# A ten-stage fp32 network on one core: the barrier behind each stage's semaphore clears, attention's row maxima 42 units ahead instead of 48, and deeper rings in attention's close

## The chip, the cores and the metric

The kernel runs on one core of one Trainium2 chip. The metric is the device time of one execution in microseconds (us). A core has five engines with queues of their own: TensorE (PE, its weight loads PEld), VectorE (DVE), ScalarE (ACT), GpSimd (POOL) and SyncE (SP), which here starts nearly every DMA.

## The reference

The input x is 8 sequences of 1024 tokens of 256 numbers. Four layers follow one another, each with a layer norm over the residual sum:

```
x = _layernorm(x + attention(x))        # 16 heads of 16, softmax over 1024 keys, then x @ proj_w.T + proj_b
x = _layernorm(x + ffn(x))              # two layers of windowed attention and a gated feed-forward
x = _layernorm(x + ttt(x))              # test-time training, a scan over minibatches of 16 tokens
x = _layernorm(x + lowrank(x))          # x @ W.T + b + (x @ V_r) @ C.T
```

The change touches the first line alone, and what stands between stages. Of attention's softmax it matters that exp is taken of scores less a maximum of each query's row, and that the division by the row's sum is done after the product with the values.

## The kernel before

Ten stages run one after another, each on all five engines: projection (`pj`), attention's core (`co`), attention's close (`cl`), then window attention and gated feed-forward twice (`wa0`, `gf0`, `wa1`, `gf1`), and the last three (`tp`, `ts`, `tc`). A stage's own DMAs and waits are written out by hand; each engine's program is a list of steps in which an operation with lag n works on the tile n steps back (`pipelined`). A stage loads its constants and first tiles while the one before it still runs: its predecessor's SP calls `constants` and `first` of the next stage.

**Between stages.** `Stage.close` leaves the stage's block (L53; its end is a barrier of all engines), has POOL drain and clear the stage's semaphores in ranges (L54), and then holds all engines at a second barrier until POOL has come to it (L55). The first instruction of the next stage on each engine stands behind both.

**Attention's core** (`attn_core`) has 32 tiles, a tile being one sequence and four of its 16 heads. The scores are computed twice. As rows (L466, two matmuls of 512 columns into one of two PSUM buffers `row_ps`) they serve only for the maxima: one reduce of DVE over 1024 keys for each (L581), 32 such units in a tile. From 32 maxima DVE makes the shift in five small operations (L589 to L599, "splits", each needing the one before it), PE turns it (L474), ACT copies it (L535, `co_shift_t`), and SP sends it in three DMAs into the rows of `q` (L407), so that the scores as columns (L483) come out with the maximum taken off. Of these ACT takes exp (L541), and PE multiplies with the values (L494). A tile has 16 turns of four column scores, two row scores and eight value matmuls; `unit` says for which tile the n-th row score and maximum of a tile's turns work. Before the first turn PE and DVE do the 32 units of tile 0 and HALF = 16 of tile 1; so the row maxima run 48 units ahead, and the n-th unit of tile t is of tile t + 1 for n < 16, of tile t + 2 behind that. The five splits stand ahead of the maxima n = 16 to 20, one at each; `invert` (a reciprocal, L612) stands at n = 22 and n = 30; the turn of the shift follows turn 11 (`TURN_SHIFT_AT`). DVE also copies the output (L606), and POOL spreads a tile's values once they have landed (L565).

**Attention's close** (`attn_close`) takes 16 steps of 512 rows. PE spreads the reciprocals over the heads' rows (share_out, L768) and projects (L777). DVE multiplies the heads by the reciprocals (divide, L833), adds x and bias (add, L840), takes the moments (L847 to L853) and the offset (L857). ACT writes the normed output (norm, L791), POOL adds the bias to x ahead of that (add_bias, L806) and takes the root (L811). Heads and reciprocals are in rings of two buffers, loaded by SP once their reader is done, x in a ring `xr` of two, and its sum with the bias in `xb`, also two. add(t) waits for norm(t - 2), in two halves; `offsets` of a tile stands one step behind its moments:

```
pipelined(ve, NC, [(divide, 0), (add, 1), (moments, 1), (offsets, 2)])
```

Of the kernel before, what the change touches and what calls it, by code (L numbers as in the profile page):

```python
# [11 lines left out]
ALU = mybir.AluOpType  # L12
# [3 lines left out]
P = 128  # L16
B, L, D = 8, 1024, 256
# [7 lines left out]
class Stage:  # L25
# [38 lines left out]
class Job:  # L64
# [8 lines left out]
    finish: Callable = nothing  # L73
    parts: int = 1

    def begin(self, eng):
        for part in range(self.parts):
            self.constants(eng, part)
# [194 lines left out]
def attn_core(nc, side, parts, values, ident, heads_out, recips_out):  # L273
# [6 lines left out]
    READS = EXPS + 1  # L280
    HALF = UNITS // 2
    TURN_SHIFT_AT = 11
    SHIFT_POS = 4 * TURN_SHIFT_AT + 4
# [5 lines left out]
    def unit(t, k, p, n):  # L289

        if n < HALF:
            return (t + 1, k + p, 1 - p, HALF + n) if not (isinstance(t, int) and t + 1 >= NI) else None
        return (t + 2, k + 1, p, n - HALF) if not (isinstance(t, int) and t + 2 >= NI) else None

# [86 lines left out]
    def run(before, after):  # L381
# [71 lines left out]
        def _(pe):  # L453
# [69 lines left out]
            turn_shift(0, 0, 0)  # L523
            for u in range(HALF):
                row_scores(1, 0, 1, u)
# [45 lines left out]
        def _(ve):  # L571
# [63 lines left out]
            for op in range(5):  # L635
                split_max(0, 0, op)
            for u in range(HALF):
                row_max(1, 1, u)
# [11 lines left out]
def attn_close(nc, side, x, heads, recips, proj_wT, proj_b_row, ident, x1):  # L650

    st = Stage(nc, "cl", side)
    w = st.sb("w", [P, DC, D])
# [4 lines left out]
    spread = st.sb("spread", [HA, HA, EA])  # L658
    h = [st.sb(f"h{i}", [P, DC, CH]) for i in range(2)]
    recip = [st.sb(f"recip{i}", [HA, CH]) for i in range(2)]  # L660
# [11 lines left out]
    set_ = st.sem("set")  # L672
    h_in = [st.sem(f"h_in{i}") for i in range(2)]
    x_in = [st.sem(f"x_in{i}") for i in range(2)]
    spread_done = st.sem("spread_done")
# [18 lines left out]

    def load_h(eng, t, k, p):
        for g in range(QUADS):
            eng.dma_start(recip[p][4 * g:4 * g + 4], recips[k, g, p].rearrange("(h r) f -> h (r f)", h=4)
                          ).then_inc(h_in[p], 16)
        eng.dma_start(h[p][:], heads[k].rearrange("(c r) n -> r c n", r=P)[:, :, p * CH:(p + 1) * CH]
                      ).then_inc(h_in[p], 16)  # L700

    def load_x(eng, t, p):
        eng.dma_start(xr[p][:], xc[t]).then_inc(x_in[p], 16)

    def constants(eng, part):
        eng.dma_start(w[:], proj_wT.rearrange("(c p) n -> p c n", p=P)).then_inc(const_in, 16)
        eng.dma_start(bias[:], proj_b_row.to_broadcast([P, D])).then_inc(const_in, 16)
        eng.dma_start(idf[:], ident).then_inc(const_in, 16)
        for t in range(2):
            load_x(eng, t, t)  # L710
        eng.wait_ge(set_, 2)
        eng.dma_start(x1[:, 0], zero[:]).then_inc(zeros_out, 16)

    def first(eng):
        for t in range(2):
            load_h(eng, t, 0, t)

# [4 lines left out]
    def run(before, after):  # L722
# [4 lines left out]
        @blk.sync  # L727
        def _(sp):
            def load(t, k, p):
                if t < 2:  # L730
                    if t == 1:
                        before.finish(sp)
                    return
                sp.wait_ge(hT_done, t * DC + DC)
                sp.wait_ge(share_mm, t * DC + DC)
                sp.sem_inc(passed, 1)
                load_h(sp, t, k, p)
                sp.wait_ge(xb_done, t + 1)
                sp.sem_inc(passed, 1)
                load_x(sp, t, p)  # L740

            def store(t, k, p):
                sp.wait_ge(normed, t * TPC + 3 * TPC)
                sp.sem_inc(passed, 1)
                sp.dma_start(x1[k, 1 + p * CH:1 + (p + 1) * CH].rearrange("(a r) c -> r a c", r=P), out[p][:]
                             ).then_inc(stored[p], 16)

            def prepare_next(t, k, p):
                if 2 <= t < 2 + after.parts:
                    after.constants(sp, t - 2)  # L750
                if t == NC - 1:
                    sp.wait_ge(zeros_out, 16)
                    after.first(sp)

            pipelined(sp, NC, [(load, 0), (prepare_next, 0), (store, 4)], peel=NC)

        @blk.tensor
        def _(pe):
# [5 lines left out]
            def share_out(t, k, p):  # L764
                pe.wait_ge(h_in[p], k * 80 + 80)
                for c in range(DC):
                    pe.wait_ge(hT_done, t * DC + c + 1)
                    pe.matmul(share_ps[p][c][:], spread[:, 8 * c:8 * c + 8].rearrange("h x e -> h (x e)"),  # L768
                              recip[p][:], start=True, stop=True).then_inc(share_mm, 1)

# [9 lines left out]

            pipelined(pe, NC, [(share_out, 0), (project, 1)])

        @blk.scalar
        def _(act):
            act.sem_inc(normed, 2 * TPC)

            def norm(t, k, p):
                act.wait_ge(offset_done, t + 1)
                act.wait_ge(stored[p], k * 16 + 16)
                for a in range(TPC):  # L790
                    act.activation(out[p][:, a], res[p][:, a], ACT.Identity, bias=offset[p][:, a:a + 1],  # L791
                                   scale=rstd[p][:, a:a + 1]).then_inc(normed, 1)

            pipelined(act, NC, [(norm, 2)])

        @blk.gpsimd
        def _(pool):
            pool.sem_inc(xb_done, 2)
            for p in range(2):
# [3 lines left out]
            def add_bias(t, k, p):  # L803
                pool.wait_ge(x_in[p], k * 16 + 16)
# [12 lines left out]

            pipelined(pool, NC, [(add_bias, 0), (root, 1), (clear_next, 0)])

        @blk.vector  # L820
        def _(ve):
# [6 lines left out]
            def divide(t, k, p):  # L828
                ve.wait_ge(h_in[p], k * 80 + 80)
                ve.wait_ge(y_mm, t * 2 + 2)  # L830
                for c in range(DC):
                    ve.wait_ge(share_mm, t * DC + c + 1 + 2 * DC)
                    ve.tensor_tensor(hT[p][:, c], h[p][:, c], share_ps[p][c][:], ALU.mult).then_inc(hT_done, 1)  # L833

            def add(t, k, p):
                ve.wait_ge(normed, t * TPC + TPC)
                for j in range(2):
                    ve.wait_ge(y_mm, t * 2 + j + 5)
                    ve.wait_ge(xb_done, t + 3)
                    ve.tensor_tensor(res[p][:, 2 * j:2 * j + 2], y_ps[p][j][:], xb[p][:, 2 * j:2 * j + 2], ALU.add  # L840
                                     ).then_inc(added, 1)
# [17 lines left out]

            pipelined(ve, NC, [(divide, 0), (add, 1), (moments, 1), (offsets, 2)])  # L860

# [1943 lines left out]
def model(nc, d, y):  # L2805
# [37 lines left out]

    before, job = Job(None, None), makers[0]("left")
    for n, make in enumerate(makers[1:] + [None]):
        after = make(("right", "left")[n % 2]) if make else Job(None, None)
        job.run(before, after)
        job.stage.close((before.stage.late if before.stage else []) + ([] if make else job.stage.late))
        before, job = job, after  # L2850
# [80 lines left out]
```

## Time and profile before

| | |
|---|---|
| three runs | 5777.32, 5778.8, 5782.92 us, median 5778.8 us |
| the profiled execution | 5777.33 us; its span, in which all stages lie, 5775.6 us |
| PE busy over the span | 96% (DVE 66%, ACT 55%, POOL 34%) |
| `pj`, 0 to 192 us | PE 170.7 us, DVE 147.1 us busy |
| `co`, 192 to 1722 us | its turns from 251 us on |
| `cl`, 1723 to 1836 us | PE 97.4 us, DVE 72.8 us busy of 113 us; mean granted TensorE clock 0.89 |
| waits in `cl` | PE for heads 4.3 us in six, the longest 1.2; DVE's add for ACT's norm 11.7 us in twelve |
| projections in `cl` | 16, mostly 3.7 us each; the first 5.2 us, and two later ones 5.4 us, with the granted clock at about 0.5 |
| `wa0`, 1836 to 2780 us; `wa1`, 3289 to 4231 us | PE 927.9 and 925.1 us busy |
| `gf0`, 2780 to 3289 us; `gf1`, 4231 to 4747 us | PE 497.6 and 499.3 us busy |
| `tp`, `ts`, `tc`, 4747 to 5776 us | PE 326.1, 357.1 and 246.0 us busy |

In the views a row `out<-in` names the tiles that an operation writes and reads, with its stage's prefix and without buffer numbers; `x8` is the number of instructions in a row, and in brackets stands how long the engine was idle ahead of it and who released it. PEq, DVEq, POOLq and SPq are the engines' sequencers, on which waits, semaphore instructions and DMA issues run.

### The profile page before, as it was taken

The page shows a single profiled execution, that of the slowest core. Times are in us where ns is not written, and L with a number is a line of the kernel's source. Part 1 is how long each engine was busy: PE and PEld are TensorE (multiplying, and loading weights), DVE is VectorE, ACT ScalarE, POOL GpSimd, SP SyncE. Part 2 cuts the span into 40 slices and gives each one's busy share as a digit, 9 for nine tenths or more (in the row PEclk, how much of TensorE's full clock was granted, in tenths as well). Part 3 has the DMA queues.
Part 4 walks back from the last instruction along what each step waited for, and adds up shares of the span by engine and source line. Part 5 has one row for each costly group of instructions (what it writes and reads, how often), then busy time and mean ns, then how long its engine had stood idle before and what let it go on. Part 6 is the DMA issues. An engine that isn't in the chain of part 4 may idle for free. (4 is left out here: it accounts for less than half of the span.)

```text
span 5775.6 us, 122061 instructions
## 1 busy us (share of the span) xinstructions
PE 5547.3 (96%) x34352; PEld 3160.6 (55%) x34352; DVE 3832.2 (66%) x9340; ACT 3164.7 (55%) x7343; POOL 1987.3 (34%) x2319
## 2 busy tenths in 40 slices
PE   8899999999988999999999899999999999999877
PEld 5232232322225666666655566666665556678666
DVE  7888888888846666666332366666644444478787
ACT  2277777777763666666211166666631112267676
POOL 2000000000004666666210166666631210057685
PEclk9799999999998999999999999999999999999898
DMA  7755656555536000100211100000022217765432
GB/s 222 146 79 82 84 83 86 78 78 78 84 50 209 27 30 30 31 30 30 82 54 48 47 28 30 30 30 30 30 77 73 73 56 229 237 224 192 140 112 84
DMA packets 513071, 496.25 MB, mean 86 GB/s; under 512 B 110816, under 2 KB 417344, under 8 KB 512960
## 3 DMA queue, kind: packets, MB, share of 16 engines
q1 hardware_dynamic: 512960, 494.92, 35.8%
q8 instruction: 51, 0.84, 0.1%
q14 instruction: 60, 0.49, 0.0%
HBM read 325.03 MB, written 168.39 MB: 85 GB/s over the span
## 5 line engine op out<-in xcount | busy, mean ns | idle before, releaser
L581 DVE TENSOR_REDUCE co_neg_max<-co_row_ps 128x1 f32<-128x1024 f32 x1024 | 1215.8, 1217 | 189.0 <-PE co_row_ps L466 187.3
L541 ACT ACTIVATE co_probs<-co_col_ps 128x512 f32<-128x512 f32 x2048 | 1117.9, 597 | 361.7 <-PE co_col_ps L483 335.1
L483 PE MATMUL co_col_ps<-co_q,co_k 99*128 99x512 bf16 x2048 | 706.4, 382 | 9.4 <-ACT co_probs L541 6.6
L1223 POOL TENSOR_TENSOR wa_probs<-wa_probs,wa_recip 128x512 f32<-128x512 f32 x512 | 522.0, 1041 | 446.5 <-DVE wa_recip L1266 446.5
L466 PE MATMUL co_row_ps<-co_k,co_q 96*128 96x512 bf16 x2048 | 632.2, 391 | 13.6 <-DVE co_idb L575 6.4
L1254 DVE CUSTOM_DVE_ANT_0 wa_sim<-wa_s_ps,wa_mask 128x256 f32<-128x256 f32 x1024 | 375.7, 414 | 383.5 <-PE wa_s_ps L1088 363.2
L1149 ACT ACTIVATE wa_probs<-wa_sim,wa_low 128x256 f32<-128x256 f32 x1024 | 510.4, 501 | 195.1 <-DVE wa_low L1254 195.1
L483 PEld LDWEIGHTS co_col_ps<-co_q,co_k 99*128 99x128 bf16 x2048 | 195.3, 96 | 656.2 <-ACT co_probs L541 481.2
L494 PE MATMUL co_o_ps<-co_probs,co_v 128*32 128x512 f32 x4096 | 545.5, 605 | 3.4 <-ACT co_probs L541 1.8
L565 POOL COPY co_v<-co_dense 128x512 f32<-128x512 f32 x32 | 19.7, 616 | 1429.3 <-DMA co_dense<-values 1429.3
L1657 DVE SCALAR_TENSOR_TENSOR gf_hg<-gf_a_ps,gf_bias,gf_ge 128x512 f32<-128x512 f32 x160 | 120.1, 750 | 579.3 <-PE gf_a_ps L1509 579.3
L1544 ACT ACTIVATE gf_ge<-gf_g_ps,gf_bias 128x512 f32<-128x512 f32 x160 | 110.0, 687 | 712.7 <-PE gf_g_ps L1509 712.7
L1057 PE MATMUL wa_qk_ps<-wa_w,wa_hT 128*128 128x512 f32 x1024 | 479.5, 611 | 1.0 <-ACT wa_hT L1138 1.0
L1206 POOL TENSOR_TENSOR wa_inv<-wa_ssq,wa_power 128x8 f32<-128x8 f32 x256 | 419.1, 1637 | 101.7 <-DVE wa_ssq L1293 88.3
L1169 ACT COPY wa_pT<-wa_p_ps 128x512 f32<-128x512 f32 x512 | 274.9, 589 | 321.9 <-PE wa_p_ps L1102 321.9
L466 PEld LDWEIGHTS co_row_ps<-co_k,co_q 96*128 96x128 bf16 x2048 | 197.3, 99 | 220.8 <-DVE co_neg_max L581 55.7
L1057 PEld LDWEIGHTS wa_qk_ps<-wa_w,wa_hT 128*128 128x128 f32 x1024 | 186.4, 192 | 231.2 <-issue 229.5
L1509 PE MATMUL gf_g_ps<-gf_hT,gf_wg 128*128 128x512 f32 x640 | 307.4, 603 | 1.8 <-ACT gf_hT L1557 1.8
L1211 POOL TENSOR_TENSOR wa_unit<-wa_turned,wa_inv 128x512 f32<-128x512 f32 x256 | 267.3, 1044 | 110.6 <-POOL wa_inv L1206 109.2
L1509 PE MATMUL gf_a_ps<-gf_hT,gf_wg 128*128 128x512 f32 x640 | 301.5, 593 | 0.0
L1527 PE MATMUL gf_y_ps<-gf_v,gf_hg 128*128 128x256 f32 x1280 | 293.4, 384 | 8.2 <-DVE gf_hg L1666 8.2
L1088 PE MATMUL wa_s_ps<-wa_kT,wa_qT 64*128 64x256 f32 x2048 | 292.4, 404 | 0.5 <-ACT wa_qT L1188 0.5
(241 smaller groups left out, 10021.4 us busy)
## 6 DMA issues: line engine op xcount, KB each, us to landing
co_q<-qk_parts SPq DMA_DIRECT2D x384, 128.0 KB, 8.4
co_k<-qk_parts SPq DMA_DIRECT2D x384, 128.0 KB, 11.2
ts_rc<-rec SPq DMA_DIRECT2D x63, 641.0 KB, 4.2
qk_parts<-pj_split SPq DMA_DIRECT2D x48, 512.0 KB, 4.2
rec<-tp_recs SPq DMA_DIRECT2D x16, 1028.0 KB, 5.5
wa_xr<-x SPq DMA_DIRECT2D x128, 128.0 KB, 2.0
x<-wa_out SPq DMA_DIRECT2D x128, 128.0 KB, 1.9
gf_x<-x SPq DMA_DIRECT2D x64, 256.0 KB, 3.3
```

The costliest lines, as they stand in the source:

```text
L466: mm = pe.matmul(row_ps[u % 2][:, half], q1[p][0:ROWS, h, qt * P:(qt + 1) * P], k1[p][0:ROWS, h, half * CH:(half + 1) * CH], start=True, s ...
L483: pe.matmul(col_ps[pos % 3][:], k2[p][0:K2, h, kt * P:(kt + 1) * P], q2[p][0:K2, h, qc * CH:(qc + 1) * CH], start=True, stop=True).then_in ...
L494: mm = pe.matmul(o_ps[32 * h:32 * h + 32, :], v[p][:, kt, h], probs[m % 4][:, h], start=(kt == 0), stop=(kt == KT - 1))
L541: act.activation(probs[m % 4][:, h], col_ps[place(m, h) % 3][:], ACT.Exp, scale=float(EA) ** -0.5).then_inc(col_read, 1)
L581: ve.tensor_reduce(neg_max[p][:, u:u + 1], row_ps[u % 2][:].rearrange("r a n -> r (a n)"), AXX, ALU.max, negate=True).then_inc(maxed, 1)
L1057: mm = pe.matmul(qk_ps[i][:], hT[p][:, c], w[:, c, i * INNER:(i + 1) * INNER], start=(c == 0), stop=(c == DC - 1))
L1149: act.activation(probs[p][:, h], sim[:, h], ACT.Exp, bias=low[:, h:h + 1], scale=-1.0, accum_out=total[:, h:h + 1]).then_inc(exped, 1)
L1206: pool.tensor_tensor(inv[:, i], ssq[:, i], power[:], ALU.pow).then_inc(inv_done[i], 1)
L1223: pool.tensor_tensor(part, part, recip[:, 2 * g:2 * g + 2].rearrange("r (h e) -> r h e", e=1).to_broadcast([P, 2, 2 * WIN]), ALU.mult).the ...
L1254: ve.tensor_tensor_reduce(out=sim[:, h], in0=s_ps[j][:, g % 2], in1=mask[p][:], scale=-1.0, scalar=3e38, op0=ALU.add, op1=ALU.min, accum_o ...
L1509: mm = pe.matmul(bank[:], wg[:, c, lo:lo + P], hT[p][:, c], start=(c == 0), stop=(c == DC - 1))
L1527: pe.matmul(y_ps[j][:, a], hg[:, m, lo:lo + P], v[:, m], start=(m == 0), stop=False)
```

## The change

It has three parts.

1. **Between stages** POOL adds one to a semaphore `cleared` behind its range clears, in the place of the second barrier, at nine of the ten ends; the last keeps the barrier. SP waits for that count ahead of issuing the constants of the stage that will reuse the cleared semaphores.
2. **The core** does LEAD = 10 units of tile 1 ahead of the turns instead of 16. So the lead is 42 units, the switch from tile t + 1 to t + 2 is at n = 22, and with it go the splits: two ahead of n = 22, two ahead of n = 23, one ahead of n = 24. The shift is turned after turn 12 instead of 11.
3. **The close** has rings of four for heads and reciprocals, and loads x straight into a ring `xb` of eight, in which POOL adds the bias in place. `constants` issues eight loads of x where it issued two, `first` four of the heads where it issued two. On DVE `add` and `moments` have lag 2 instead of 1 and `offsets` lag 3 instead of 2; norm, root and the store go back with them; and the next stage's constants are issued from step 4 on instead of 2. The programs of PE, POOL and DVE are unrolled.

```diff
-    def close(self, spent):
+    def close(self, spent, cleared):
         self.stack.close()
         self.nc.clear_and_free_semaphores(self.sems + spent)
-        self.nc.all_engine_barrier()
+        if cleared:
+            self.nc.gpsimd.sem_inc(cleared, 1)
+        else:
+            self.nc.all_engine_barrier()
...
+    def own(self, eng):
+        if self.cleared:
+            eng.wait_ge(*self.cleared)
     def begin(self, eng):
+        self.own(eng)
...
-    HALF = UNITS // 2
-    TURN_SHIFT_AT = 11
+    LEAD = 10
+    SPLIT_AT = UNITS - LEAD
+    TURN_SHIFT_AT = 12
...
-            for u in range(HALF):
+            for u in range(LEAD):
                 row_scores(1, 0, 1, u)
...
-                    if HALF <= n < HALF + 5 and not last:
-                        split_max(t + 1, 1 - p, n - HALF)
+                    if SPLIT_AT <= n < SPLIT_AT + 3 and not last:
+                        for op in range(2 * (n - SPLIT_AT), min(2 * (n - SPLIT_AT) + 2, 5)):
+                            split_max(t + 1, 1 - p, op)
...
+    H_RING, X_RING = 4, 8
-    h = [st.sb(f"h{i}", [P, DC, CH]) for i in range(2)]
-    xr = [st.sb(f"xr{i}", [P, TPC, D]) for i in range(2)]
-    xb = [st.sb(f"xb{i}", [P, TPC, D]) for i in range(2)]
+    h = [st.sb(f"h{i}", [P, DC, CH]) for i in range(H_RING)]
+    xb = [st.sb(f"xb{i}", [P, TPC, D]) for i in range(X_RING)]
...
-        for t in range(2):
-            load_x(eng, t, t)
+        for t in range(X_RING):
+            load_x(eng, t)
...
-            pipelined(act, NC, [(norm, 2)])
+            pipelined(act, NC, [(norm, 3)])
...
-                pool.wait_ge(added, t * 2 + 2)
-                pool.tensor_tensor(xb[p][:], xr[p][:], bias[:].rearrange("r (a c) -> r a c", a=1
+                pool.tensor_tensor(xb[n][:], xb[n][:], bias[:].rearrange("r (a c) -> r a c", a=1
...
-            pipelined(ve, NC, [(divide, 0), (add, 1), (moments, 1), (offsets, 2)])
+            pipelined(ve, NC, [(divide, 0), (add, 2), (moments, 2), (offsets, 3)], peel=NC)
```

**DVE in a tile of the core.** Before, the five splits stand one to one between maxima, beginning with the unit n = 16 and the copy of the output (`co_neg_max1` is the tile t + 1's, whose 32 maxima are complete ahead of the first split):

```order
L589 CAST co_shift<-co_neg_max 128x32 [waits co_shift_mm,co_maxed]
L578 ISA
L580 ISA [waits co_row_mm]
L581 TENSOR_REDUCE co_neg_max<-co_row_ps 128x1 [waits co_dve]
L602 ISA
L603 ISA [waits co_v_mm]
L606 COPY co_o_sb<-co_o_ps 128x512 [waits co_gathered0,co_stored0]
L591 REGISTER_ALU
L593 TENSOR_TENSOR co_left<-co_neg_max,co_shift 128x32 [waits co_dve]
```

After, the first two stand behind the reciprocal of n = 22 and ahead of that unit's maximum:

```order
L626 RECIPROCAL co_recip<-co_total 128x16 [waits co_recip_out1,co_gathered1]
L600 REGISTER_ALU
L603 CAST co_shift<-co_neg_max 128x32 [waits co_shift_mm,co_maxed]
L605 REGISTER_ALU
L607 TENSOR_TENSOR co_left<-co_neg_max,co_shift 128x32 [waits co_dve]
L592 ISA
L594 ISA [waits co_row_mm]
L595 TENSOR_REDUCE co_neg_max<-co_row_ps 128x1 [waits co_dve]
L605 REGISTER_ALU
L609 CAST co_shift<-co_left 128x32 [waits co_dve]
L605 REGISTER_ALU
L611 TENSOR_TENSOR co_least<-co_left,co_shift 128x32 [waits co_dve]
```

What moved: reciprocal, split, split and maximum now follow one another at one place, where before a maximum stood between each two of them.

**POOL at the end of `pj`.** Before, it leaves the block, clears (one range), and waits at the barrier before it goes on to the core:

```order
L53 UNCONDITIONAL_BRANCH
L54 ISA [waits barrier_Pool_Activation_PE_DVE_SP_gather]
L555 UNCONDITIONAL_BRANCH [waits barrier_Pool_Activation_PE_DVE_SP_gather]
L692 MEMSET cl_zero 8x256 [waits pj_stored1,pj_stored0]
L693 MEMSET cl_power 128x4
```

After, the second wait is gone (the four other engines lose theirs as well), and the clears stand as they stood:

```order
L54 UNCONDITIONAL_BRANCH
L55 ISA [waits barrier_Pool_Activation_PE_DVE_SP_gather]
L569 UNCONDITIONAL_BRANCH
L707 MEMSET cl_zero 8x256 [waits pj_stored1,pj_stored0]
L708 MEMSET cl_power 128x4
```

What moved: nothing on POOL's row but the wait.

**SP, the close's constants**, issued in the core ahead of its first tile. Before:

```order
L706 DMA cl_w<-proj_wT 128x2x256 [waits pj_stored1,pj_stored0]
L707 DMA cl_bias<-proj_b_row 128x256
L708 DMA cl_idf<-ident 128x128
L703 DMA cl_xr0<-x 128x4x256
L703 DMA cl_xr1<-x 128x4x256
```

After (the eight loads in one row):

```order
L722 DMA cl_w<-proj_wT 128x2x256 [waits cleared,pj_stored1,pj_stored0]
L723 DMA cl_bias<-proj_b_row 128x256
L724 DMA cl_idf<-ident 128x128
L719 DMA cl_xb<-x 128x4x256 x8
```

What moved: six more loads of 512 KB stand ahead of the core's shift rows on the same queue.

## Rows read from the trace of the kernel before

**Rows 1.** Windows: span, busy us (instructions) of five engines, clock, DMA share, GB/s.

```profile
251.00:1717.00 1466.00, 1451.28 (x8129) 430.45 (x8127) 1215.78 (x1260) 1119.23 (x2079) 19.10 (x31) 1.00 0.57 78
```

**Rows 2.** The core's first part: DVE timeline, then ACT's first exp.

```profile
193.90 37.66 DVE L581 TENSOR_REDUCE co_neg_max<-co_row_ps 128x1 f32<-128x1024 f32 x32 [1.23 <-PE co_row_ps L466]
231.60 0.18 DVE L589 CAST co_shift<-co_neg_max 128x32 bf16<-128x32 f32 x1
...
232.48 0.18 DVE L599 CAST co_shift<-co_least 128x32 bf16<-128x32 f32 x1
...
251.98 0.60 ACT L541 ACTIVATE co_probs<-co_col_ps 128x512 f32<-128x512 f32 x1 [18.62 <-PE co_col_ps L483]
```

**Rows 3.** Lines 53 to 55: duration ns min/median/max, first and last start.

```profile
L53 DVEq EVENT_SEMAPHORE  x1: 21/21/21, 191.7 to 191.7; - x1
L55 DVEq EVENT_SEMAPHORE  x1: 21/21/21, 192.2 to 192.2; - x1
...
L53 DVEq EVENT_SEMAPHORE  x1: 21/21/21, 5443.1 to 5443.1; - x1
L55 DVEq EVENT_SEMAPHORE  x1: 21/21/21, 5444.8 to 5444.8; - x1
...
L54 POOLq EVENT_SEMAPHORE_RANGE_CLEAR  x56: 44/46/142, 191.8 to 5774.7; - x56
```

**Rows 4.** SP timeline of the core's start, and a window of its DMA.

```profile
208.71 2.57 SPq L703 DMA_DIRECT2D cl_xr<-x  x2
...
233.43 2.24 SPq L407 DMA_DIRECT2D co_q<-co_shift_t  x3
...
225.00:230.00 5.00, 4.43 (x10) 0.52 (x8) 5.00 (x5) 0.00 (x0) 0.00 (x0) 0.50 0.00 0
```

**Rows 5.** ACT in the last tiles: turns with row scores, then without.

```profile
1647.51 2.23 ACT L541 ACTIVATE co_probs<-co_col_ps 128x512 f32<-128x512 f32 x4 [0.61 <-PE co_col_ps L483]
1650.35 2.23 ACT L541 ACTIVATE co_probs<-co_col_ps 128x512 f32<-128x512 f32 x4 [0.61 <-PE co_col_ps L483]
...
1655.72 2.06 ACT L541 ACTIVATE co_probs<-co_col_ps 128x512 f32<-128x512 f32 x4 [0.59 <-PE co_col_ps L483]
1658.29 2.07 ACT L541 ACTIVATE co_probs<-co_col_ps 128x512 f32<-128x512 f32 x4 [0.50 <-PE co_col_ps L483]
```

**Rows 6.** A tile's turns, DVE's and PE's timelines round n = 22 to 24.

```profile
834.76 0.24 DVE L612 RECIPROCAL co_recip<-co_total 128x16 f32<-128x16 f32 x1
834.92 1.16 DVE L581 TENSOR_REDUCE co_neg_max<-co_row_ps 128x1 f32<-128x1024 f32 x1
...
836.90 0.60 PE L466 MATMUL co_row_ps<-co_k,co_q 96*128 96x512 bf16 x2
```

**Rows 7.** The next tile: POOL's copy of the values and a split of DVE.

```profile
875.28 0.62 POOL L565 COPY co_v<-co_dense 128x512 f32<-128x512 f32 x1 [49.41 <-DMA co_dense<-values]
...
875.36 0.57 DVE L595 CAST co_shift<-co_left 128x32 bf16<-128x32 f32 x1
```

**Rows 8.** The shift's DMAs, their time to landing in the core, and PE's next tile.

```profile
837.44 1.82 SPq L407 DMA_DIRECT2D co_q<-co_shift_t  x3
...
co_q<-co_shift_t SPq DMA_DIRECT2D x96, 8.0 KB, 1.9
...
847.81 0.81 PE L483 MATMUL co_col_ps<-co_q,co_k 99*128 99x512 bf16 x2
```

**Rows 9.** The close: all offsets, DVE's timeline, PE's timeline.

```profile
L857 DVE SCALAR_TENSOR_TENSOR cl_offset<-cl_mv,cl_rstd x16: 153/154/164, 1743.6 to 1831.1; 128x4 f32<-128x4 f32 x16
...
1746.04 1.29 DVE L840 TENSOR_TENSOR cl_res<-cl_y,cl_xb 128x512 f32<-128x512 f32 x2 [1.05 <-ACT cl_out L791]
...
1749.29 0.15 DVE L857 SCALAR_TENSOR_TENSOR cl_offset<-cl_mv,cl_rstd 128x4 f32<-128x4 f32 x1
...
1735.27 1.98 PE L768 MATMUL cl_share_ps<-cl_recip,cl_spread 16*128 16x512 f32 x4
...
1740.83 1.98 PE L768 MATMUL cl_share_ps<-cl_recip,cl_spread 16*128 16x512 f32 x4
```

More of the change, by code:

```diff
@@ L74 @@
     parts: int = 1
+    cleared: tuple = ()
+    def own(self, eng):
+        if self.cleared:
+            eng.wait_ge(*self.cleared)
     def begin(self, eng):
+        self.own(eng)
         for part in range(self.parts):
@@ L289, in unit @@
     def unit(t, k, p, n):
-        if n < HALF:
-            return (t + 1, k + p, 1 - p, HALF + n) if not (isinstance(t, int) and t + 1 >= NI) else None
-        return (t + 2, k + 1, p, n - HALF) if not (isinstance(t, int) and t + 2 >= NI) else None
+        if n < SPLIT_AT:
+            return (t + 1, k + p, 1 - p, LEAD + n) if not (isinstance(t, int) and t + 1 >= NI) else None
+        return (t + 2, k + 1, p, n - SPLIT_AT) if not (isinstance(t, int) and t + 2 >= NI) else None
     def place(m, h):
@@ L636, in _ @@
                 split_max(0, 0, op)
-            for u in range(HALF):
+            for u in range(LEAD):
                 row_max(1, 1, u)
@@ L658, in attn_close @@
     spread = st.sb("spread", [HA, HA, EA])
-    h = [st.sb(f"h{i}", [P, DC, CH]) for i in range(2)]
-    recip = [st.sb(f"recip{i}", [HA, CH]) for i in range(2)]
-    xr = [st.sb(f"xr{i}", [P, TPC, D]) for i in range(2)]
-    xb = [st.sb(f"xb{i}", [P, TPC, D]) for i in range(2)]
+    h = [st.sb(f"h{i}", [P, DC, CH]) for i in range(H_RING)]
+    recip = [st.sb(f"recip{i}", [HA, CH]) for i in range(H_RING)]
+    xb = [st.sb(f"xb{i}", [P, TPC, D]) for i in range(X_RING)]
     hT = [st.sb(f"hT{i}", [P, DC, CH]) for i in range(2)]
@@ L672, in attn_close @@
     set_ = st.sem("set")
-    h_in = [st.sem(f"h_in{i}") for i in range(2)]
-    x_in = [st.sem(f"x_in{i}") for i in range(2)]
+    h_in = [st.sem(f"h_in{i}") for i in range(H_RING)]
+    x_in = [st.sem(f"x_in{i}") for i in range(X_RING)]
     spread_done = st.sem("spread_done")
@@ L693, in clear, with load_h, load_x @@
         pool.memset(power[:], -0.5).then_inc(set_, 1)
-    def load_h(eng, t, k, p):
+    def load_h(eng, t):
+        k, p, n = t // 2, t % 2, t % H_RING
         for g in range(QUADS):
[L697 to L703, printed above, removed]
+            eng.dma_start(recip[n][4 * g:4 * g + 4], recips[k, g, p].rearrange("(h r) f -> h (r f)", h=4)
+                          ).then_inc(h_in[n], 16)
+        eng.dma_start(h[n][:], heads[k].rearrange("(c r) n -> r c n", r=P)[:, :, p * CH:(p + 1) * CH]
+                      ).then_inc(h_in[n], 16)
+    def load_x(eng, t):
+        eng.dma_start(xb[t % X_RING][:], xc[t]).then_inc(x_in[t % X_RING], 16)
     def constants(eng, part):
@@ L714, in first @@
     def first(eng):
-        for t in range(2):
-            load_h(eng, t, 0, t)
+        for t in range(H_RING):
+            load_h(eng, t)
     def finish(eng):
@@ L729, in load @@
             def load(t, k, p):
[L730 to L740, printed above, removed]
+                if t == 1:
+                    before.finish(sp)
+                if t >= H_RING:
+                    sp.wait_ge(hT_done, (t - H_RING) * DC + 3 * DC)
+                    sp.wait_ge(share_mm, (t - H_RING) * DC + 3 * DC)
+                    sp.sem_inc(passed, 1)
+                    load_h(sp, t)
+                if t >= X_RING:
+                    sp.wait_ge(added, (t - X_RING) * 2 + 6)
+                    sp.sem_inc(passed, 1)
+                    load_x(sp, t)
             def store(t, k, p):
@@ L748, in prepare_next @@
             def prepare_next(t, k, p):
-                if 2 <= t < 2 + after.parts:
-                    after.constants(sp, t - 2)
+                if t == H_RING:
+                    after.own(sp)
+                if H_RING <= t < H_RING + after.parts:
+                    after.constants(sp, t - H_RING)
                 if t == NC - 1:
@@ L838, in add @@
                     ve.wait_ge(y_mm, t * 2 + j + 5)
-                    ve.wait_ge(xb_done, t + 3)
-                    ve.tensor_tensor(res[p][:, 2 * j:2 * j + 2], y_ps[p][j][:], xb[p][:, 2 * j:2 * j + 2], ALU.add
+                    ve.wait_ge(xb_done, t + 1)
+                    ve.tensor_tensor(res[p][:, 2 * j:2 * j + 2], y_ps[p][j][:], xb[t % X_RING][:, 2 * j:2 * j + 2], ALU.add
                                      ).then_inc(added, 1)
@@ L2842, in model @@
                                d["b_last_row"], d["v_rT"], d["c_T"], ident, y)]
+    cleared = nc.alloc_semaphore("cleared")
     before, job = Job(None, None), makers[0]("left")
@@ L2847, in model @@
         after = make(("right", "left")[n % 2]) if make else Job(None, None)
+        if n:
+            after.cleared = (cleared, n)
         job.run(before, after)
-        job.stage.close((before.stage.late if before.stage else []) + ([] if make else job.stage.late))
+        last = make is None
+        job.stage.close((before.stage.late if before.stage else []) + (job.stage.late + [cleared] if last else []),
+                        None if last else cleared)
         before, job = job, after
```

20 lines of the change are left out of this document (11 added, 9 removed).

## The prediction

> **What bounds the kernel now.** The windows by stage come first, since the change touches the core, the close and the nine places between stages, and nothing inside the other eight stages. In the core's turns the reader is to see PE busy for 1451 of 1466 us at full clock, with DVE at 1216 [rows 1]: 32 tiles, 45.8 us each, bounded by PE. What DVE or POOL save in there is worth nothing unless PE was waiting for it. Ahead of the turns it is the other way round: DVE's timeline has 32 maxima in one unbroken piece of 37.66 us, and ACT's first exp comes at 251.98 after 18.62 us without work [rows 2]. So maxima done before the first turn lie bare on the path. Last, the timelines of the close and the rows of the lines between stages show two chains in which no engine is busy throughout: DVE's add waits for ACT's norm [rows 9], and all engines wait at the second barrier for POOL's clears [rows 3].
>
> **The barriers.** What the change takes from the path is the stretch from the release of the block's end (line 53) to the release behind the clears (line 55), read on DVE. The first of nine pairs is 191.7 and 192.2, the last 5443.1 and 5444.8 [rows 3]; the nine in order are 0.5, 0.9, 1.1, 1.4, 1.5, 1.4, 1.3, 1.1 and 1.7 us, together 10.9. They grow with the number of range clears, 56 in all with the last stage's eight [rows 3]. For this to be a gain, whatever starts a stage must be ready at the earlier release. The first work of a stage is done on PE and DVE with tiles that SP loaded during the stage before, and POOL's part comes later: in the close its first product is needed by add(0), some 10 us in. POOL's own start does not move, the clears remain its work. I take the whole: **-10.9**. Bounds: 0, if at every start something else is late by as much, and -10.9, since nothing more was held there. SP's new waits for `cleared` come a whole stage behind the clear they ask for, so they cost nothing; POOL's extra add at nine places is about one such instruction, 0.02 us, and one more range to clear at the end I estimate at **+0.1** from the 46 ns of one clear with its drain.
>
> **The lead of 42 units.** DVE does six maxima fewer before the turns. One costs 37.66 / 32 = 1.177 us, back to back [rows 2], so **-7.1**; the turns begin at about 244.9 in the clock of before. The matmuls of these six go away on PE at the same time, hidden behind DVE. The six are done at the other end: the units of the last tile but one that were ahead of schedule now fill three more turns there. A turn with row scores takes 1650.35 - 1647.51 = 2.84 us, one without 1658.29 - 1655.72 = 2.57 [rows 5], so 3 x 0.27 = **+0.8**. This is bounded: the work is the same, and in a turn PE has room only for what ACT's exps leave.
>
> Does anything else hold the start of the turns? The shift of tile 0 must be in `q`. SP sends its three rows at 233.43 for 2.24 us, with 1.9 us to landing [rows 4, 8]: in by about 238, with 7 us to spare. But SP now has six more loads of x ahead of them, at 208.71 in its timeline [rows 4]. The two of before took 2.57 us to issue, so six take 7.7 more and SP is through at about 224, before 233.43. Of the traffic, 225 to 230 was a window with a DMA share of 0.00 [rows 4]; six loads of 512 KB at the rate of the close's rings need some 9 us and end by 232 or so. Priced at nothing; without that cover each us of lateness past 7 is one us of time.
>
> **The splits.** Before, one split and one maximum alternate; after, at n = 22, the reciprocal, two splits and a maximum come in a row. Reciprocal at 834.76, maximum at 834.92 [rows 6]. Put two splits between: independent they add some 0.1 to 0.16 each, dependent ones followed each other at (232.48 - 231.60) / 4 = 0.22 [rows 2]. So the maximum starts at 835.2 to 835.5 and ends, 1.16 to 1.23 later, at 836.4 to 836.7. PE needs its buffer for n = 24, at 836.90 before, at 836.7 after, since the turn that stood ahead of it (0.2 us) goes one turn back. The stall is then between nothing and 0.07 us a tile, over 30 tiles 0 to +2; I take **0**, since most of the interval lies below. Two splits more at n = 23 have 0.8 us of slack. The Trainium skill (VectorE: DVE Perf Modes, section The DRAIN you can't avoid) says that chaining operations through semaphores costs nothing over the flush that every operation pays. By that rule the two splits would cost as little as independent ones and the stall would be nothing; the rows' 0.22 against 0.18 of duration leaves room for a little.
>
> What the move of the splits removes: in one tile a split of DVE took 0.57 us instead of 0.18 while POOL copied the values, 875.28 to 875.90 [rows 7], and PE's next row scores came 0.3 us late. Three of the 32 tiles have this, a tile of 46.1 in place of 45.8. With the splits 8.5 us later POOL's copy no longer falls on them: **-0.9**. The Trainium skill (SBUF — State Buffer, section Who interferes with whom) has it that VectorE in a two-port mode and GpSimd lock one shared pair of ports in turn, each for a whole instruction, and that `tensor_reduce` never does. The row agrees: the cast waits, and the maxima beside such copies keep their 1.2 us. By the rule the gain is whole if the copies meet maxima only, and 0.3 us a tile if they should now meet a split or DVE's copy.
>
> The shift's DMAs go with the turn: SP's three at 837.44 for 1.82 us [rows 8] become about 840.3 to 842.1, landed at 844.0. The next tile's column scores begin about 847.8 [rows 8]: 3.8 us to spare, so nothing, and queued behind them on SP is only the output of that tile.
>
> **The close.** Now: offsets at 1743.6 to 1831.1, sixteen of them [rows 9]; the last follows its neighbour by 1.2, so fourteen cycles take 86.3 us, 6.17 each. The undisturbed cycle is 5.72 us, 1743.57 to 1749.29, and it is a chain: offset, norm, add (1.29), stats, aggregate, variance, offset; in it DVE's add waits 1.05 us for ACT [rows 9]. PE's own step is 1740.83 - 1735.27 = 5.56 [rows 9]. What lifts 5.72 to 6.17 are late heads (PE waits for them six times, 4.3 us in all) and two projections at half clock. Rings of four, filled ahead, take the late heads away, and a lag more decouples DVE from PE's slips. The chain norm to add stays, since `res` and `out` still have two buffers: the cycle cannot fall below 5.72. So 14 x 0.45 = -6.2.
>
> Against it, the start is later. add(0) now stands behind divide(2), which needs share(2), 1735.27 on [rows 9]: add(0) at about 1738 where it was at 1733.7. divide(3) needs share(3), 1740.83 on, and offset(0) stands behind moments(1): about 1747.05 where it was 1743.57, +3.5. The end is the same from the last offset on. Together **-2.7**; bounds -6.2 (a start that costs nothing) and +3.5 (a cycle that stays at 6.17).
>
> **The sum** is -10.9 + 0.1 - 7.1 + 0.8 + 0 - 0.9 - 2.7 = -20.7 us. The profiled execution took 5777.33 (span 5775.6), so 5756.6; it is the fastest of three and the median lies 1.5 above it: **5758 us**.
>
> **The rivals.**
> *The close gains nothing.* For it: the two slow projections follow waits of PE, and with a start 3.5 us later the half-clock stretch at the beginning may be as long; against it: DMA has room earlier, so the waits for heads should go. Cycle at 6.17 and late start: 5758 + 6.2 = 5764; half of it 5761.
> *The barrier's time is given back.* For it: POOL still clears for up to 1.5 us while the others run, and it holds back `finish` and the first memsets; wherever a stage needs a POOL product or a landing in its first microseconds, the wait is only renamed. Half of it: 5763.5; all: 5769, no change measurable.
> *Slower.* The pile at n = 22. PE's buffer is freed within about 0.07 us of its need by my sum; were each of the splits 0.35 us longer than the rows have it, or PE's order less forgiving, every tile would pay. With 20.7 us won elsewhere it decides from 20.7 / 31 = 0.67 us a tile; slower by over 0.2% takes 1.05 us a tile, as much as a whole maximum. At 1.2 us (one maximum late each tile) it gives 5758 + 37 = 5795. Against it: only two of 16 turns have a pile, and DVE idles 0.3 to 0.5 us in most turns.
> *The lead buys nothing.* If x loads and shift rows get in each other's way by more than 7 us, the first exp stays near 252: 5758 + 7 = 5765.
>
> **Chances.** The forecast 0.58, the close gaining nothing or half 0.18, barriers given back in part 0.09 and wholly 0.05, the lead buying nothing 0.05, the pile 0.05. Faster by over 0.2% (11.6 us, below 5767, which is about what a measurement can tell from no change): 0.82; within it 0.13; slower 0.05, for the pile and what I don't see. The range takes the best close (-3.5) and the spread of the runs below, and two of the half misses above: 5750 to 5768.
>
> **What would show it.** Line 53's release and the stage's first instruction 0.3 us behind it, with POOL's clears beside the others' work; ACT's first exp near 244.4, some 0.5 us for the first barrier included; tiles of 45.8 us without the three of 46.1; PE's row scores at n = 24 without a wait for DVE; offsets from about 3.5 us later than now, each 5.7 from the last; no wait of PE for heads. The prediction is wrong if tiles are longer by 0.1 us or more (3 us over all), or if the first waits of a stage name a DMA or POOL.

## The result: 5750.1 us, and the profile after

The changed kernel takes 5750.08 us in the median of five runs (5747.68 to 5752.63), the kernel before 5778.8 (5776.62 to 5783.3). The ratio is 0.9949 with an interval of 0.9935 to 0.9963: 29 us less, where the forecast was 21 less. Taken as the ratio of the same 5778.8 it is 5749.3, 0.7 us under the low end of the forecast's range. The profiled execution took 5747.68 us, its span 5745.9.

The windows of the changed kernel (span, busy us of five engines, clock, DMA share, GB/s), for the core's turns [rows 1], the whole close and the close's middle:

```profile
244.00:1707.00 1463.00, 1451.33 (x8134) 431.80 (x8136) 1222.70 (x1264) 1119.28 (x2079) 19.02 (x31) 1.00 0.59 79
1713.00:1823.00 110.00, 94.34 (x320) 60.75 (x320) 73.37 (x225) 33.09 (x64) 54.72 (x36) 0.89 0.65 207
1735.00:1808.00 73.00, 73.00 (x270) 48.98 (x270) 58.67 (x182) 25.86 (x50) 43.12 (x26) 1.00 0.76 240
```

PE's work in the core is what it was. In the middle of the close it is now busy for 73.00 of 73 us, at full clock.

**Between stages** the rows that answer to [rows 3], at the end of the core (lines 54 and 55 are what 53 and 54 were), then the timeline of what starts there:

```profile
L54 DVEq EVENT_SEMAPHORE  x1: 21/21/21, 1713.9 to 1713.9; - x1
...
L55 POOLq EVENT_SEMAPHORE_RANGE_CLEAR  x3: 44/46/141, 1714.0 to 1714.4; - x3
...
1714.17 0.28 DVE L843 COPY cl_spread<-cl_idf 16x256 f32<-16x256 f32 x1 [1.66 <-PEq L54]
...
1714.56 2.89 PE L787 MATMUL cl_share_ps<-cl_recip,cl_spread 16*128 16x512 f32 x3 [6.75 <-DVE cl_spread L843]
1714.90 2.34 POOL L824 TENSOR_TENSOR cl_xb<-cl_xb,cl_bias 128x1024 f32<-128x1024 f32 x1 [77.09 <-DMA heads<-co_o_sb]
```

DVE's first instruction stands 0.3 us behind the release (1713.9), while POOL is still clearing; POOL itself comes 1.0 us behind it, and nobody waits for it.

**The core's start and a pile of splits**, timelines of DVE, SP and ACT, for [rows 2] and [rows 6]:

```profile
192.99 37.66 DVE L595 TENSOR_REDUCE co_neg_max<-co_row_ps 128x1 f32<-128x1024 f32 x32 [1.20 <-PE co_row_ps L480]
...
208.13 17.50 SPq L719 DMA_DIRECT2D cl_xb<-x  x8
...
244.01 0.60 ACT L555 ACTIVATE co_probs<-co_col_ps 128x512 f32<-128x512 f32 x1 [11.56 <-PE co_col_ps L497]
...
826.97 0.24 DVE L626 RECIPROCAL co_recip<-co_total 128x16 f32<-128x16 f32 x1
827.13 0.14 DVE L603 CAST co_shift<-co_neg_max 128x32 bf16<-128x32 f32 x1
827.30 0.19 DVE L607 TENSOR_TENSOR co_left<-co_neg_max,co_shift 128x32 f32<-128x32 f32 x1
827.52 1.23 DVE L595 TENSOR_REDUCE co_neg_max<-co_row_ps 128x1 f32<-128x1024 f32 x1
```

The first exp stands 52.7 us behind the stage's release where it stood 59.8 behind it. In the pile the maximum starts 0.55 us behind the reciprocal (0.16 before), and all tiles between the second and the last but one take 45.8 or 45.9 us: the pile costs nothing, and the three tiles of 46.1 to 46.2 us are gone. The first tile takes 46.9 us (46.4 before) and the last but one 44.8 (44.1).

**The close** [rows 9]: the offsets, the first two adds, and the waits of the stage:

```profile
L876 DVE SCALAR_TENSOR_TENSOR cl_offset<-cl_mv,cl_rstd x16: 153/154/164, 1738.9 to 1819.1; 128x4 f32<-128x4 f32 x16
...
1730.15 1.28 DVE L859 TENSOR_TENSOR cl_res<-cl_y,cl_xb 128x512 f32<-128x512 f32 x2
1735.72 1.28 DVE L859 TENSOR_TENSOR cl_res<-cl_y,cl_xb 128x512 f32<-128x512 f32 x2
...
DVE cl_res L859 <- ACT cl_out L810: 10.0, 10, 2.2
```

The first offset stands 25.0 us behind the release (21.2 before). The two adds follow each other by 5.57 us. No wait of PE for heads is left in the stage, and no wait of DVE's aggregate for the statistics; before there were these (us, times, longest):

```profile
PE cl_share_ps L768 <- DMA cl_h<-heads: 4.3, 6, 1.2
...
DVE cl_mv L851 <- DVE cl_stats L847: 2.2, 14, 0.2
```

**Where the time went by stages.** The length of a stage is from the release that starts it to the release at the end of its block, both read on DVE; the pairs of rows 3 stand apart. In us, of the profiled executions:

| kernel | pairs | co | cl | wa1 | gf1 | tc |
|---|---|---|---|---|---|---|
| before | 11.0 | 1529.4 | 112.5 | 940.1 | 514.6 | 328.5 |
| before, second profile | 11.0 | 1529.9 | 114.4 | 940.5 | 514.4 | 324.1 |
| e1 barriers | 0 | 1530.3 | 115.7 | 942.4 | 512.7 | 327.1 |
| e9 barriers, again | 0 | 1530.4 | 116.8 | 938.4 | 512.6 | 323.8 |
| e2 core | 11.0 | 1522.5 | 116.4 | 940.9 | 514.6 | 328.6 |
| e3 close | 10.0 | 1530.4 | 108.7 | 941.1 | 512.6 | 326.2 |
| e5 core and close | 10.0 | 1522.2 | 109.1 | 941.0 | 512.6 | 323.9 |
| changed | 0 | 1522.6 | 109.1 | 939.5 | 512.6 | 323.4 |
| changed, again (e4) | 0 | 1523.1 | 109.4 | 939.5 | 512.6 | 323.4 |
| e6 barrier ahead of tc kept | 1.4 | 1523.0 | 109.3 | 939.5 | 512.6 | 325.4 |
| e7 lag 1 | 0 | 1522.6 | 105.1 | 939.6 | 512.6 | 323.7 |
| e8 lead 8 | 0 | 1520.2 | 108.8 | 939.3 | 512.6 | 323.3 |
| e11 both | 0 | 1519.9 | 104.6 | 939.4 | 512.6 | 323.3 |
| e12 turn 14 | 0 | 1551.3 | 108.9 | 939.3 | 512.6 | 324.7 |

Between the two profiled executions of the result: -11.0 for the pairs, -6.8 core, -3.5 close, -5.2 `tc`, -2.0 `gf1`, -0.6 `wa1`, -0.4 `pj`, +0.4 in `tp`, and -0.6 for the last pair, which both kernels keep (2.2 us before, 1.6 after); that is the whole of 29.7. Taken as the mean of two profiles of each kernel, the differences are -11.0 for the pairs, -6.8 core, -4.2 close, -2.9 `tc` and -1.9 `gf1`, with the small ones -26.2 in all.

The pairs themselves became shorter by the close's part: with it POOL clears 46 ranges in the whole kernel instead of 56 (e3, e5), and the nine pairs add up to 10.0 instead of 11.0 us.

### The profile page after: what moved, and what is told of

Same layout as the page of the kernel before. It is cut to its first block and busy times, and to the rows that moved or that the text cites. A ratio compares the mean times of both kernels' runs of the same rounds, so it can differ in the third digit from the quotient of the medians.

```text
span 5745.9 us, 121710 instructions
## 1 busy us (share of the span) xinstructions
PE 5536.3 (96%) x34352; PEld 3156.0 (55%) x34352; DVE 3831.8 (67%) x9340; ACT 3163.4 (55%) x7343; POOL 1984.0 (35%) x2319
```

## The experiments

**e1 to e4: each part alone, and the changed kernel again.** The first is before with only this:

```diff
-        self.nc.all_engine_barrier()
+        if cleared:
+            self.nc.gpsimd.sem_inc(cleared, 1)
```

(and SP's waits), the second only the core's hunks, the third only the close's.

> Only the second barrier behind the range clears is gone at nine ends; core and close as before. Theory A: the parts add up, and the barriers are worth what their pairs of releases add to, -11.0 us, and nothing else; each stage keeps its own length within 0.5 us. Theory B: what the whole change gained beyond the forecast (about -2 us in gf1, -5 us in tc) comes from starting these stages without the barrier, TensorE's clock falling at fewer places there: -16 to -19 us, and tc is near 323 us instead of 328.5. Rival C: the gain of the barriers is partly renamed: -5 us.

Measured: 5759.0 us (5758.65 to 5771.39, six runs), against 5779.07 in the 22 runs of before; ratio 0.9967 [0.9955, 0.998].

> Only the core's lead of 42 units, the splits in pairs and the later turn; close and barriers as before. Theory A: -6.8 us, the length that the core lost in the changed kernel (1522.6 for 1529.4 us), nothing in the other stages. Theory B the same, -6.8. Rival C: any shift of the later stages in time moves the places where TensorE's clock falls, so tc and gf1 change by several us here too, with either sign: -2 to -14.

Measured: 5774.46 us, ratio 0.9991 [0.9982, 1.0].

> Only the close's rings, lags and unrolled programs. Theory A and B: -3.5 us, the close's length falls from 112.5 to 109.1 us, and tc and gf1 stay. Rival C: tc and gf1 differ by several us, and the total is anywhere between 0 and -9.

Measured: 5772.08 us, ratio 0.9987 [0.9978, 0.9996].

> The changed kernel once more, unchanged, for a second profile of it. Theory A and B: the stages have the lengths of the first profile within 0.5 us, tc near 323 us, gf1 near 512.6 us, and the total is -28 us. If lengths of tc and gf1 are a matter of the single execution, they come out elsewhere, tc between 323 and 329 us.

Measured: 5749.32 us (5747.98 to 5751.03), ratio 0.9949 [0.9935, 0.9963].

By the medians the parts give -20, -4.6 and -7.0, which is -31.7 where the whole gives -29.8. But the table shows that none of them is what the part itself does. In e2 the core is 6.9 us shorter than in before, and yet the kernel gained only 4.6: its close, in which nothing was changed, took 116.4 us. e1 takes out 11.0 in pairs, gains 20 by its median, and ranges over 12.7 us; its profile is of its slowest execution. None near its median of 5759.0 was profiled, so what that gained beyond the pairs is not located. Theory A, that stages left alone keep their length, is wrong. Theory B, that `tc` gains by its missing barrier, doesn't stand as it was put: e1 had none and took 327.1 there. Rival C held: stages with not one instruction changed came out several us longer or shorter (`gf0`, not in the table, took 509.7 us in e2, e3 and e5 and 508.1 or less in all others).

Where the difference sits, the windows show, for the same 70 us of the close (from 25 us behind its release) in before, its second profile, e1, e9, e2, e3 and the changed kernel:

```profile
1747.40:1817.40 70.00, 65.67 (x223) 42.34 (x221) 50.62 (x157) 22.84 (x44) 36.77 (x22) 0.95 0.89 281
```

```profile
1748.50:1818.50 70.00, 65.86 (x219) 42.40 (x217) 49.25 (x154) 22.83 (x44) 36.28 (x22) 0.93 0.90 268
```

```profile
1748.30:1818.30 70.00, 65.10 (x215) 41.83 (x215) 49.24 (x154) 22.05 (x43) 35.47 (x23) 0.93 0.88 264
```

```profile
1747.60:1817.60 70.00, 65.24 (x209) 41.90 (x208) 47.97 (x152) 20.76 (x40) 33.73 (x21) 0.90 0.88 262
```

```profile
1740.20:1810.20 70.00, 65.32 (x210) 41.89 (x210) 47.71 (x152) 21.28 (x41) 33.94 (x22) 0.90 0.87 265
```

```profile
1749.20:1819.20 70.00, 69.38 (x255) 45.99 (x253) 54.83 (x169) 26.64 (x52) 40.79 (x25) 1.00 0.75 243
```

```profile
1738.90:1808.90 70.00, 70.00 (x256) 46.22 (x255) 55.02 (x170) 26.76 (x52) 41.19 (x25) 1.00 0.77 245
```

With the old close PE stands still for 4 to 5 of 70 us, mostly waiting for heads, and the granted clock is 0.90 to 0.95, that is, 7 to 14 us at 1.2 GHz instead of 2.4; it gets 209 to 223 matmuls done. With the new one the clock is 1.00 and it gets 255 done. The Trainium skill (TensorE: Matmul & The Clock Gate, section HAM oscillation — how this bites in real kernels) describes this coupling: after a wait for a DMA between two bursts of matmuls the next burst starts at the lower clock. The trace agrees: where the heads' waits, 1.2 us at the longest before, are gone, the falls in the middle are gone, in all nine profiles with deeper rings. The old close took 112.5 and 114.4 us in two executions of the kernel before, and 115.7 to 116.8 in three of kernels that differ from it elsewhere (e1, e9, e2). The profile that the forecast was made from had the shortest of the five.

**e5 and e6: without the barriers' part, and with one barrier kept.**

> The changed core and the changed close together, with the second barriers all kept. Theory D, drawn from the first four runs: the close's old form lost 3 to 4 us more whenever TensorE's clock fell in its middle (its length was 112.5, 115.7 and 116.4 us in three kernels, 108.7 to 109.4 in all with the new form), so core and close together give -6.8 and -3.9 against the profile of before, near -12 with what tc and gf1 do by themselves; median 5764 to 5769. Theory A: -10.7, 5768. If the changed kernel's short tc (323.4 us in both of its profiles) comes of the close and core, tc is 323.4 here too and the total -16.

Measured: 5762.17 us (5757.27 to 5762.94, ten runs), ratio 0.9974 [0.9965, 0.9984]; 12.5 above the changed kernel's ten runs (median 5749.7). Each measured against the runs of before that were made beside it, e5 gives -14.5 and e4 -29.8, 15.3 apart. So with the rest of the change in place the barriers are worth 12.5 to 15 us, for pairs of 10.0. Where the rest sits is open: e5's profile, with a `tc` of 323.9, is of the fastest of its ten executions, 4.9 us below their median.

e6, in which `barrier` is true behind `ts` and the last stage:

```diff
         if cleared:
             self.nc.gpsimd.sem_inc(cleared, 1)
-        else:
+        if barrier:
             self.nc.all_engine_barrier()
```

> The changed kernel, but the second barrier stays at one place, ahead of the last stage tc. Theory A: +1.7 us over the changed kernel, the length of that pair, so about 5751.5. Theory B (tc's gain of 5.1 us comes from its start without the barrier): tc back at 328.5 us, in all +6.8, about 5757. Theory D: tc's length depends on where TensorE's clock falls in it, which a start moved by 1.7 us can change: tc anywhere from 323 to 329 us, and its difference has its counterpart in the half-clock stretches.

Measured: 5752.7 us (5750.3 to 5753.28), ratio 0.9957 [0.9944, 0.9971]: 3 us more than the changed kernel, for a pair of 1.4 in its profile. `tc` took 325.4 us there, 2.0 more than in the changed kernel and 3.1 short of theory B. The windows from 240 to 265 us behind the start of `tc`, of before, of its second profile, of e6 and of the changed kernel:

```profile
5684.80:5709.80 25.00, 22.33 (x102) 19.20 (x101) 21.47 (x80) 19.79 (x40) 17.57 (x24) 0.86 0.27 84
```

```profile
5685.70:5710.70 25.00, 22.55 (x110) 19.64 (x109) 21.48 (x80) 19.51 (x39) 17.57 (x24) 0.93 0.27 85
```

```profile
5664.50:5689.50 25.00, 20.99 (x97) 18.24 (x96) 21.49 (x80) 18.91 (x37) 17.52 (x24) 0.86 0.26 82
```

```profile
5660.90:5685.90 25.00, 23.39 (x121) 20.34 (x120) 21.49 (x81) 20.17 (x41) 17.59 (x23) 0.98 0.27 85
```

The executions with `tc` at 328.5 and 325.4 have the clock at 0.86 here, that with 324.1 at 0.93, those with 323.4 at 0.98 (0.99 in e4). This is one of two places. PE's rows of before show both, first the 48 matmuls some 254 us behind the start of `tc`, then the stage's last 16:

```profile
5698.84 12.52 PE L2648 MATMUL tc_y<-tc_w,tc_xT 128*128 128x256 f32 x48
...
5754.67 6.78 PE L2648 MATMUL tc_y<-tc_w,tc_xT 128*128 128x256 f32 x16 [0.78 <-ACT tc_xT L2680]
```

and of the changed kernel:

```profile
5674.68 10.53 PE L2667 MATMUL tc_y<-tc_w,tc_xT 128*128 128x256 f32 x48
...
5728.51 3.72 PE L2667 MATMUL tc_y<-tc_w,tc_xT 128*128 128x256 f32 x16 [0.78 <-ACT tc_xT L2699]
```

The first group takes 2.0 us longer in before, at a mean clock of 0.84 instead of 1.00, and the last 3.1, at 0.54 instead of 1.00; together that is 5.1 of the 5.2 us of `tc`. In the second profile of before they take 11.23 (clock 0.94) and 3.72 us (1.00). It is the place of a fall that counts, and not the time at the lower clock: e4 spends 87.9 us of `tc` at 1.2 GHz, nearly as much as the 89.6 of before, and is as short as the first profile of the changed kernel with 79.0. Its falls lie earlier in the stage, where PE has waits that take them up (before waits there 33.9 us in 22 for ACT).

The same for `gf1`'s 2.0 us, in its first 25 us, in before and in the changed kernel:

```profile
4230.30:4255.30 25.00, 20.48 (x69) 15.30 (x70) 7.35 (x24) 3.35 (x5) 6.28 (x3) 0.59 0.78 230
```

```profile
4212.20:4237.20 25.00, 20.89 (x74) 14.93 (x75) 7.75 (x25) 3.83 (x5) 6.30 (x3) 0.66 0.79 235
```

The work is the same, and the clock is up a little sooner. Why it falls at one place in one execution and not in another was not settled. For `tc` it is a matter of the execution in the kernel before (328.5 and 324.1), and in the changed kernel the short one both times. With the barrier ahead of `tc` kept, six profiles have 323.9 to 328.6 us, 326.1 in the mean; without it seven have 323.3 to 324.7 and e1's 327.1, mean 324.1. So the missing barrier doesn't decide it, but that it makes the short `tc` more frequent is not ruled out. `gf1` is 514.4 or more in three profiles and 512.6 in all others, with e3 among them, in which only the close was changed.

**e7 and e8: can it be better?** e7 takes the lags back and keeps the rings:

```diff
-            pipelined(ve, NC, [(divide, 0), (add, 2), (moments, 2), (offsets, 3)], peel=NC)
+            pipelined(ve, NC, [(divide, 0), (add, 1), (moments, 1), (offsets, 2)], peel=NC)
```

with norm at lag 2, root at 1, the store at 6.

> The changed kernel with the close's rings of four and eight, but add and moments back at lag 1, offsets and norm at 2, root at 1, the store at 6. If the late start (first offset 3.9 us later than before, behind the stage's release) comes from the lags, it goes: first offset 21 us behind the release instead of 25. If the cycle stays at 5.6 to 5.7 without the extra lag, the close falls from 109.1 to 105.5 to 107 us and the total by 2 to 3.5. Rival: with lag 1 the half-clock stretches in the middle return, the close is 109 us or more and nothing is won.

Measured: 5745.25 us (5744.24 to 5750.5), ratio 0.9948 [0.9935, 0.9962]; the close 105.1 us. The ratio is within the interval of the changed kernel's: the runs of before had a median of 5776.66 beside e5 to e8 and 5779.07 beside e1 to e4, so that medians of these groups can be some 3 us apart by themselves. The gain of 4.0 us is read from the stage. Its offsets:

```profile
L876 DVE SCALAR_TENSOR_TENSOR cl_offset<-cl_mv,cl_rstd x16: 153/154/164, 1736.1 to 1815.5; 128x4 f32<-128x4 f32 x16
```

The first stands 21.9 us behind the release (1714.2), and the sixteen take 79.4 us, in the changed kernel 80.2. So the extra lag buys nothing in the cycle and costs 3.1 us at the start; all of the close's gain is the rings', with the unrolling that went with them, and no run separates these two.

```diff
-    LEAD = 10
-    TURN_SHIFT_AT = 12
+    LEAD = 8
+    TURN_SHIFT_AT = 13
```

> The changed kernel with a lead of 40 units instead of 42 (LEAD = 8), splits at n = 24, 25 and 26 and the shift turned after turn 13. By the same working, two maxima less ahead of the turns, 2.35 us, and one more turn with row scores at the end, 0.27: core 1520.5 us, total -2.1 against the changed kernel. Rival: the shift rows land a turn later, with about 1 us to spare of what were 3.8; if they come late, every tile pays, and from 0.07 us a tile the gain is gone.

Measured: 5746.54 us (5744.18 to 5750.95), ratio 0.9949 [0.9935, 0.9963]; the core 1520.2 us, -2.4 against the changed kernel's 1522.6, as worked out. In the ratio it doesn't show.

**e9 and e10: second profiles.**

> The kernel of the first run (only the barriers gone) once more, for a second profile: its first was of an execution of 5771.4 us, four of its other five took 5758.7 to 5759.0. If the difference of 12 us lies in where TensorE's clock falls, an execution near 5759 shows close near 112.5 (it was 115.7), tc near 323.5 (327.1) and wa1 near 939.5 us (942.4), and the core, gf0, gf1, tp and ts as before within 1 us.

Measured: one execution of 5763.25 us. `tc` and `wa1` were the short ones, as expected; the close was not, at 116.8.

> The kernel of before once more, for a second profile. If stage lengths belong to a kernel, tc is 328.5 and gf1 514.6 us again; if they belong to the single execution, tc lies anywhere between 323 and 329 us and gf1 at 512.6 or 514.6.

Measured: 5773.85 us, `tc` 324.1, `gf1` 514.4. The kernel before itself varies by 4.4 us in `tc` and 1.8 in the close.

**e11: both together.**

> The two improvements together on the changed kernel: the close with rings of four and eight and lags of before, and a lead of 40 units with the shift turned after turn 13. Worked out from the stage lengths of the single ones, -4.0 for the close and -2.4 for the core: 5743 us, some 6.4 below the changed kernel; 0.6% below the kernel of before. Rival: the close starting 2.4 us earlier brings the half-clock stretches back in some stage, 5746.

Measured: 5743.0 us (5740.45 to 5747.19), ratio 0.9941 [0.9927, 0.9954]: 6.7 us below the changed kernel's median, with the core at 1519.9 and the close at 104.6 us, which are 7.2 us less in the two stages.

**e12: the turn at 14.**

> The changed kernel with the shift turned after turn 14 instead of 12, nothing else. By the working of the forecast the shift rows of a tile then land 5.7 us later, 1.9 us behind the start of the next tile's column scores, and PE waits there: +1.9 us for each of some 30 tiles, core 1580 instead of 1522.6 us. If the spare time was more than the 3.8 us that the forecast had, the cost is less, down to nothing from 5.7 us of spare time on.

Measured: 5780.38 us, the core 1551.3. A tile takes 46.7 to 46.8 us, 0.9 more, and PE has this wait, which the changed kernel has not (window 300 to 1600; us, times, longest):

```profile
PE co_col_ps L497 <- DMA co_q<-co_shift_t: 26.8, 27, 1.0
```

Two turns of 2.84 are 5.7 us, so the spare time was some 4.8 us, not the forecast's 3.8. A wait of 1.0 us makes the tile 0.9 us longer, so nearly all of it is paid, in every tile.

## Why the prediction was wrong

**"Nothing inside the other eight stages": this is the step that failed most.** The forecast gave them no term and no reason. Between the two profiled executions they gave -7.8 us: `tc` -5.2, `gf1` -2.0, the others -0.6 together. The profiled execution became 29.7 us shorter where the sum was 20.7, so this is 7.8 of the 9.0 that the sum lacked. The rows above show where it sits: 2.0 and 3.1 us in two groups of matmuls near the end of `tc`, at a clock of 0.84 and 0.54 instead of 1.00, and the first 25 us of `gf1`. Part of it is the choice of the execution: in the mean of two profiles of each kernel the eight stages give -3.6. Why the clock falls less at these places after the change stays open.

**The close, -2.7: mis-sized.** It measured -3.5 between the profiled executions, -4.2 in the mean of two profiles of each kernel, and -6.1 if all five profiles with the old form (115.2 in the mean) are set against seven with the new one (109.0). Late heads gone and a later start (+3.9, forecast +3.5) came as told. The floor did not: "the cycle cannot fall below 5.72" was wrong, as it is 5.64 us in the changed kernel and 5.58 in e7, with `res` and `out` in two buffers as before. In e7 DVE's add still waits for ACT, 14.6 us in fourteen; what is gone from the chain is DVE's wait of 0.16 us between statistics and aggregate, which may be the unrolling's doing and was not tested alone. PE, at 5.56 us a step and without a gap, now bounds the cycle. The forecast's reason for the longer lag failed too: e7 has the short cycle without it. And the 6.17 us of before was one execution's, the fastest of five: its second profile had 6.28.

**Barriers, -10.9 + 0.1: right in the mechanism.** The pairs are gone, and the close starts 0.3 us behind the first release. The last pair, where the forecast added 0.1, became 0.6 shorter, and 1.0 of the 11.0 would have gone with the close's part alone, for the fewer range clears. A little is given back: `tp` takes 333.6 to 334.1 us in all nine profiles without its barrier and 332.7 to 333.2 in the five with it.

**The lead, -7.1 + 0.8 - 0.9: right.** The core went from 1529.4 to 1522.6, -6.8 against -7.2; the new core took 1522.7 us in the mean of six profiles, the old one 1530.1 in five. The first exp moved by 7.1, the three long tiles are gone, the last but one is 0.7 longer as told, and the first is 0.5 longer, which was not. The pile was right at its lower end. The eight loads of x delayed nothing, with less cover on SP than told: they took 17.5 us to issue, from 208.13 on, where I had 10.3, and SP was through at 227.2, before the shift rows at 232.5. The DMA engines were busy until about 233 us (a share of 0.94 from 228 to 233 and 0.30 in the 5 us behind), much as forecast.

Of the rivals none came. The range reached 10 us up for them but only 8 down, with no room for a gain outside the core, the close and the pairs.

## What to carry to other kernels

A stage in which PE has gaps between its matmuls need not have one length: here its clock fell at other places in other executions, and it mattered only where PE itself was the bound. In the close, removing 4.3 us of waits, with the unrolling, made fourteen cycles 7.3 us shorter. Take such a stage's length of before from several profiles, give stages that the edit doesn't touch a term of their own, and leave a forecast made from one profile as much room below as above. When a deeper ring and a longer lag come together, try the ring alone: here the lag only made the start later.

## What the hardware showed

In the core's turns, where PE is busy without gaps, a tile takes 45.8 or 45.9 us in both profiles of the changed kernel, and the clock is 1.00. In `tc` PE is busy for three quarters of the time (246.0 of 328.5 us before), and the mean clock is 0.86. There 48 matmuls took 12.5, 11.2 or 10.5 us and the last 16 took 6.8 or 3.7, by where the clock fell, in two executions of one kernel too. Beside that, a barrier of all engines with range clears ahead of it costs 0.5 us with one range and 1.6 to 2.2 with eight, and in this kernel nothing on the other four engines had to wait for it.
